# The intermediate y goes through memory as the transposed block: 128-byte pieces out, 1 KB rows back

## The chip, the cores and the metric

The kernel runs on the 8 cores of one Trainium2 chip. Each core takes two of the sixteen sequences and works alone; nothing is exchanged between cores. The time of an execution is the device time of the slowest core, in microseconds. The names of the engines: TensorE (PE; its weight loads are PEld), VectorE (DVE), ScalarE (ACT), GpSimd (POOL), and SyncE (SP), which only issues DMAs.

## The reference, cut to what matters

```python
# layer 1: linear attention over sequences of 1024 tokens, D = 512, 16 heads
qkv = x @ Wqkv.T + bqkv
q, k = rope(rmsnorm(q, gq)), rope(rmsnorm(k, gk));  qf, kf = relu(q), relu(k)
vk   = einsum('bhlp,bhld->bhpd', [v, 1], kf)            # sums over the sequence
attn = (vk qf)[:-1] / ((vk qf)[-1] + EPS_LIN)
y    = layernorm(x + rmsnorm(attn @ Wout.T + bout, gout))
# layer 2: channel mix
y_prev = y shifted by one token (zeros at a sequence's start)
xr = mu_r * y + (1 - mu_r) * y_prev;   xk = mu_k * y + (1 - mu_k) * y_prev
out = layernorm(y + sigmoid(xr @ W_r.T) * (square(relu(xk @ W_k.T)) @ W_v.T))
```

All products are float32 to nearly full precision: each operand is split into a high and a low part, and a product is three matmuls (high x high, low x high, high x low).

## The kernel before, in words

A core has 2048 tokens in 16 tiles of 128 (`TILES`), and in the channel mix 8 blocks of two tiles (`BT = 2`, `BLOCKS = 8`, `BLK = 256`). The program is written out by slots s. In slots 0 to 15 a slot does the q, k, v products of tile s and, 9 slots later, the attention output of tile s - 9. From slot 16 (`MIX_START`) two slots make a block of the channel mix: block b has its key product and one receptance product in the first, its value products in the second slot. The attention tail of the last 9 tiles runs beside it, up to slot 24. Each engine has its own list of instructions in program order, and waits on semaphores; nothing reorders them at run time.

The two layers want y in different layouts. `y_write` (L792, ScalarE) makes y with tokens on the partitions; the mix wants channels on the partitions and tokens along the row (`yT`, part of `area`), with the token before the block in column 0. The way there, per tile t, is:

- `y_transpose` (L1066, VectorE, 12 slots after the tile's first products) transposes y in squares of 32 x 32 into `y_blocks`. There is one `y_blocks`, so it waits until the DMAs of tile t - 1 have landed (`y_out`).
- `y_leave` (L314, SyncE) writes `y_blocks` to `y_mid` in memory, in four DMAs of 64 KB, after `d_yb`, the transpose.
- `y_return` (L328, SyncE) reads a tile of `y_mid` back into `yT` in four DMAs of 64 KB. It waits until its tile's leave has landed, and until `yT`'s half is free. It stands in slot 15 for block 0, in slot 16 for block 1, and in each second slot for the block two further on, right behind the leave of that block's second tile.

`before_part` (L760, ScalarE) and `mixed` (L1086, VectorE) then make xk and xr from `yT`; each splits into high (`mixed_high`, L772) and low (`mixed_low`, L1093 on VectorE for xk, L1367 on GpSimd for xr). These are TensorE's operands in `key_product` (psum_q, L404 to L407) and `receptance_product` (psum_k). `gated` (L1105), `z_residual` (L1109) and `z_stats` (L1054) work on the value product's result.

In VectorE's list of a second slot `y_transpose` stands ahead of `mixed_low(b + 1, 0)`. Two transposes of a block thus follow each other with one slot between them.

SyncE's list in slot 15 has the returns of block 0, then eight weight loads of 256 KB (L371, L373: the receptance and value weights), then the leave of tile 3. SyncE takes its list in order; while it waits for a semaphore, everything behind stands. `x_res` (L364) are the rows of x for the residual, `out` (L383) the results.

Of the kernel before, what the change touches and what calls it, by code (L numbers as in the profile page):

```python
# [28 lines left out]
F32 = mybir.dt.float32  # L29
F32R = mybir.dt.float32r  # L30

P = 128
# [19 lines left out]
def postnorm_layer(nc, x, x_T, w_kqv, b_kqv, g_kq, w_out, b_out, g_out, w_ffn, mu_rk,  # L52
# [3 lines left out]
    KC = D // P  # L56
# [4 lines left out]
    TILES = TOKENS // P  # L61
# [3 lines left out]
    BT = 2  # L65
    BLK = BT * P
    BLOCKS = TILES // BT
# [5 lines left out]
    Y_RING = 10  # L73
    SQ_SIDE = 32
    GROUPS = P // SQ_SIDE
    Y_BACK = 16 * BT * GROUPS
    LAST = TILES - 1
    HALVES = [slice(0, D // 2), slice(D // 2, D)]

    y_mid = nc.dram_tensor("y_mid", (TILES, GROUPS, GROUPS, SQ_SIDE, KC * SQ_SIDE), F32, kind="Internal").ap()  # L80

    ctx = ExitStack()

    def sb(name, shape, dt=F32):
        return ctx.enter_context(nc.sbuf_tensor(name, shape, dt))
# [24 lines left out]
    with ctx:  # L110
# [42 lines left out]
        yT = cut([P, 2, KC, BLK + 1])  # L153
# [22 lines left out]
        ones = sb("ones", [P, P])  # L176
        ones_r = sb("ones_r", [P, D], F32R)
        y = sb("y", [P, Y_RING, D])
        y_blocks = sb("y_blocks", [P, GROUPS, KC * SQ_SIDE])
        mu = sb("mu", [P, 2, KC])  # L180
        mu_rest = sb("mu_rest", [P, 2, KC])
        half = sb("half", [P, 2])
# [67 lines left out]
        d_yb, y_out, y_back = sem("d_yb"), sem("y_out"), [sem("y_back0"), sem("y_back1")]  # L250
# [38 lines left out]
        @block.sync  # L289
        def _(sp):  # L290
            def load_x(s):
                if s >= 2:
                    sp.wait_ge(d_x, s - 1)
                sp.dma_start(xT_in[:, s % 2], x_T[s]).then_inc(x_loaded[s % 2], 16)

            def load_w(w, chunks=range(KC)):
                for c in chunks:
                    sp.dma_start(w_stage[w][c], w_kqv[c * P:(c + 1) * P, w * D:(w + 1) * D]) \
                        .then_inc(w_in[w][c], 16)

            def load_bias(w):
                sp.dma_start(bias_kqv[:, w], b_kqv[:, w]).then_inc(bias_in[w], 16)

            def load_gain(w):
                sp.dma_start(gain_kq[:, w], g_kq[:, w]).then_inc(gain_in[w], 16)

            def mix_weights(which, c):
                return w_ffn[(which * KC + c) * P:(which * KC + c + 1) * P, :]

            def y_leave(t):  # L310

                sp.wait_ge(d_yb, t + 1)
                for j in range(GROUPS):
                    sp.dma_start(y_mid[t, :, j], y_blocks[:, j]).then_inc(y_out, 16)  # L314

            def y_return(t):

                b, i = divmod(t, BT)
                sp.wait_ge(y_out, 16 * GROUPS * (t + 1))
                if b == 0:  # L320
                    sp.wait_ge(d_x, TILES)
                elif b == 1:
                    sp.wait_ge(p_kr, TILES)
                need(sp, d_m, 2 * KC * (b - 1))
                need(sp, p_c, b)
                for g in range(GROUPS):
                    first = 1 + i * P + g * SQ_SIDE
                    sp.dma_start(yT[:, b % 2, :, first:first + SQ_SIDE],  # L328
                                 y_mid[t, g].rearrange("j f (c t) -> (j f) c t", t=SQ_SIDE)).then_inc(y_back[b % 2], 16)

            sp.dma_start(bias_row, b_kqv[0:1, WK]).then_inc(row_in, 16)
            load_x(0)
            load_w(WK)
            load_x(1)
            load_w(WQ, [0])
            load_bias(WQ)
            load_w(WQ, [1, 2, 3])
            load_w(WV)
            load_bias(WV)
            load_gain(WK)  # L340
            sp.dma_start(cos_t[:, :, :], rope_cos).then_inc(const_in, 16)
            sp.dma_start(sin_t[:, :, :], rope_sin).then_inc(const_in, 16)
            load_x(2)
            load_bias(WK)
            load_gain(WQ)
            sp.dma_start(ident[:, :], identity).then_inc(out_in, 16)
            sp.dma_start(bias_o[:, :], b_out).then_inc(out_in, 16)
            sp.dma_start(gain_o[:, :], g_out).then_inc(out_in, 16)
            sp.dma_start(mu[:, :, :], mu_rk).then_inc(out_in, 16)

            for s in range(SLOTS):
                if 0 < s and s + 2 < TILES:
                    load_x(s + 2)
                if s == 1:
                    sp.wait_ge(d_w[WK], KC)
                    for c in range(KC):
                        sp.dma_start(key_stage[c], mix_weights(1, c)).then_inc(key_in, 16)
                if s == 2:
                    for c in range(KC):
                        sp.dma_start(wo[:, c], w_out[c * P:(c + 1) * P, :]).then_inc(wo_in, 16)  # L360
                n = attn_tile(s)
                if n is not None:
                    need(sp, p_h, n - 1)
                    sp.dma_start(x_res[:, n % 2, :], x[n * P:(n + 1) * P, :]).then_inc(res_loaded[n % 2], 16)  # L364
                if s == MIX_START - 1:
                    for t in range(BT):
                        y_return(t)
                if s == TILES - 1:
                    sp.wait_ge(d_qs, REC_AFTER)
                    for c in range(KC):  # L370
                        sp.dma_start(rec_stage[c], mix_weights(0, c)).then_inc(rec_in, 16)  # L371
                    for c in range(KC):
                        sp.dma_start(val_stage[c], mix_weights(2, c)).then_inc(val_in, 16)  # L373
                if within(s - Y_LAG, TILES) is not None:
                    y_leave(s - Y_LAG)
                b, second = mix_slot(s)
                if s == MIX_START or (second and 0 <= b < BLOCKS - 2):
                    for t in range(BT):
                        y_return(BT * (b + 1 + second) + t)
                t = within(s - MIX_START - 1, TILES)  # L380
                if t is not None and t < LAST:
                    sp.wait_ge(a_zo, t + 1)
                    sp.dma_start(out[t * P:(t + 1) * P, :], z_out[:, t % 2, :]).then_inc(stored[t % 2], 16)  # L383
            for h, cols in enumerate(HALVES):
                sp.wait_ge(d_zo, h + 1)
                sp.dma_start(out[LAST * P:, cols], z_out[:, LAST % 2, cols]).then_inc(stored[LAST % 2], 16)
            sp.wait_ge(stored[0], 16 * (TILES // 2))
            sp.wait_ge(stored[1], 16 * (TILES // 2 + 1))
# [565 lines left out]
        def _(dve):  # L954
# [107 lines left out]
            def y_transpose(t):  # L1062

                dve.wait_ge(a_yw, t + 1)
                need(dve, y_out, 16 * GROUPS * t)
                nc.vector.transpose(  # L1066
                    y_blocks[:, :, :].rearrange("p j (c t) -> p c j t", t=SQ_SIDE),
                    y[:, t % Y_RING, :].rearrange("p (c j f) -> p c j f", j=GROUPS, f=SQ_SIDE)).then_inc(d_yb, 1)

            def mixed(b, i):  # L1070
# [424 lines left out]
```

## Time and profile before

| | us |
|---|---|
| three timed runs | 362.31, 364.35, 364.81 (median 364.35) |
| the profiled execution | 362.73 |
| its span, slowest core (core 1) | 360.6 |
| TensorE busy | 344.5 (96%) |
| VectorE busy | 272.5 (76%) |
| ScalarE busy | 226.7 (63%) |
| GpSimd busy | 174.1 (48%) |
| DMA, share of 16 engines | 31.5% |
| DMA packets | 54947, of them 35585 under 512 bytes |

The profiled execution's 362.73 us are its span and 2.1 us around it. It lies inside the spread of the three timed runs and 1.6 us below their median. Busy time of TensorE is the time in which a matmul was under way; they overlap, so what counts is how long none was. All times below are in us from the start of the span of core 1, the slowest. L numbers are lines of the kernel before.

### The profile page before, as it was taken

The numbers are of one execution on the slowest core, as the hardware profiler recorded it, in microseconds if no ns is written. First come the engines' busy times: TensorE is split into PE (matmuls) and PEld (weight loads), VectorE is DVE, ScalarE is ACT, GpSimd is POOL, SyncE is SP. The second block draws the span as 40 slices with busy tenths as digits, with TensorE's granted clock in tenths as the row PEclk, the third lists the DMA queues.
The fourth block names the chain that finished last, engine by engine and source line by source line (L and its number), as shares of the span: only waits on it lengthen the run. The fifth ranks groups of instructions, "written<-read, shape, count | busy, mean of one in ns | idle before, by whom it ended". The sixth has DMA issues, their size and how long they took to land.

```text
span 360.6 us, 6460 instructions; the slowest of 8 cores (358.7 to 360.6 us)
## 1 busy us (share of the span) xinstructions
PE 344.5 (96%) x2167; PEld 283.5 (79%) x2167; DVE 272.5 (76%) x470; ACT 226.7 (63%) x462; POOL 174.1 (48%) x280
## 2 busy tenths in 40 slices
PE   7999999999999999999999999999999998978993
PEld 5787888887677888888677898988888878867983
DVE  3768655555889888986799999999999657464645
ACT  4867566557566565654977685584884865746641
POOL 2037744444336657657663285484572763205222
PEclk9999999999999999999999999999999998999999
DMA  6995001112102131137405152423424413233011
GB/s 180 309 324 179 31 32 30 31 29 60 58 3 58 61 87 31 41 81 175 145 1 103 47 114 62 96 80 93 96 57 119 105 57 75 58 97 67 31 54 63
DMA packets 54947, 30.84 MB, mean 86 GB/s; under 512 B 35585, under 2 KB 44417, under 8 KB 54914
## 3 DMA queue, kind: packets, MB, share of 16 engines
q1 hardware_dynamic: 54914, 30.43, 31.5%
q8 instruction: 17, 0.28, 0.3%
q14 instruction: 16, 0.13, 0.1%
HBM read 22.03 MB, written 8.39 MB: 84 GB/s over the span
## 4 chain that ended last, share of the span: by engine, by line
PE 47%; DVE 26%; issue 7%; DMA 5%; POOL 5%; ACT 4%; SPq 4%; DVEq 0%; POOLq 0%; ACTq 0%
PE psum_k L404 5%; DVE area L1086 4%; PE psum_k L407 4%; PE psum_k L406 4%; PE psum_q L404 4%; PE psum_q L406 4%; PE psum_q L407 4%; PE psum_v L404 4%; PE psum_v L406 3%; PE psum_v L407 3%; DVE stats L1054 3%; DVE q_prod L1018 3%; PE psum_o L404 2%; DVE area_r L1098 2%; DMA y_mid<-y_blocks 2%
## 5 line engine op out<-in xcount | busy, mean ns | idle before, releaser
L1273 POOL TENSOR_TENSOR area<-area 128x256 f32<-128x256 f32 x32 | 24.1, 774 | 50.1 <-DVE area L988 50.1
L1330 POOL TENSOR_SCALAR var_eps<-mean_var 128x1 f32<-128x1 f32 x32 | 10.8, 337 | 75.9 <-DVE mean_var L1056 73.5
L404 PE MATMUL psum_q<-wa_hi,key_hi 128*128 128x256 f32 x128 | 37.4, 292 | 5.2 <-DVE wa_lo L1093 5.2
L772 ACT ACTIVATE wa_hi<-area 128x512 fp32r<-128x512 f32 x32 | 19.6, 626 | 29.3 <-DVE area L1086 29.3
L404 PE MATMUL psum_v<-wa_hi,area_r 128*128 128x512 f32 (+1 forms) x92 | 36.9, 401 | 0.0
L406 PE MATMUL psum_q<-wa_lo,key_hi 128*128 128x256 f32 x128 | 36.8, 287 | 0.0
L407 PE MATMUL psum_q<-wa_hi,key_lo 128*128 128x256 f32 x128 | 36.7, 287 | 0.0
L406 PE MATMUL psum_v<-wa_lo,area_r 128*128 128x512 f32 (+1 forms) x92 | 35.5, 386 | 0.0
L407 PE MATMUL psum_v<-wa_hi,area_r 128*128 128x512 f32 (+1 forms) x92 | 35.4, 385 | 0.0
L404 PEld LDWEIGHTS psum_q<-wa_hi,key_hi 128*128 128x128 f32 x128 | 25.1, 196 | 6.5 <-issue 6.5
L1273 POOL TENSOR_TENSOR q_ring<-area 128x256 f32<-128x256 f32 x32 | 23.9, 767 | 13.0 <-DVE area L988 13.0
L1325 POOL TENSOR_TENSOR h_sum<-h_sum,x_res 128x512 f32<-128x512 f32 x16 | 22.5, 1406 | 11.2 <-DVE h_sum L1049 11.2
L1086 DVE SCALAR_TENSOR_TENSOR area<-area,mu 128x256 f32<-128x256 f32 x64 | 26.8, 475 | 0.0
L404 PE MATMUL psum_k<-wa_hi,area_r 128*128 128x512 f32 x64 | 25.4, 397 | 1.4 <-DVE wa_lo L958 1.4
L760 ACT ACTIVATE area<-area,mu_rest 128x256 f32<-128x256 f32 x56 | 24.5, 499 | 3.4 <-DMA area<-y_mid 3.4
L404 PE MATMUL psum_k<-wa_hi 128*128 128x512 f32 x64 | 25.1, 393 | 1.3 <-POOL wa_lo L1367 1.3
L1098 DVE TENSOR_TENSOR area_r<-area,area_r 128x512 fp32r<-128x512 f32 x16 | 15.9, 991 | 13.6 <-ACT area L783 13.6
L404 PE MATMUL psum_o<-fold_hi,qT_hi 128*128 128x512 f32 x64 | 25.8, 403 | 0.1
L404 PE MATMUL psum_q<-wa_hi,area_r 128*128 128x512 f32 x64 | 25.4, 397 | 0.0
L406 PEld LDWEIGHTS psum_q<-wa_lo,key_hi 128*128 128x128 f32 x128 | 25.2, 197 | 0.1
L407 PEld LDWEIGHTS psum_q<-wa_hi,key_lo 128*128 128x128 f32 x128 | 25.1, 196 | 0.0
L406 PE MATMUL psum_o<-fold_lo,qT_hi 128*128 128x512 f32 x64 | 25.0, 390 | 0.0
(184 smaller groups left out, 1046.6 us busy)
## 6 DMA issues: line engine op xcount, KB each, us to landing
area<-x_T SPq DMA_DIRECT2D x16, 256.0 KB, 2.7
x_res<-x SPq DMA_DIRECT2D x16, 256.0 KB, 3.2
y_mid<-y_blocks SPq DMA_DIRECT2D x64, 64.0 KB
area<-y_mid SPq DMA_DIRECT2D x64, 64.0 KB, 2.8
out<-area SPq DMA_DIRECT2D x15, 256.0 KB, 2.7
y<-w_kqv SPq DMA_DIRECT2D x8, 256.0 KB, 6.6
y<-w_ffn SPq DMA_DIRECT2D x6, 256.0 KB, 8.5
q_ring<-w_kqv SPq DMA_DIRECT2D x4, 256.0 KB, 8.3
```

Of the source, the lines that this page charges most:

```text
L404: nc.tensor.matmul(psum, lhs_hi(c), rhs_hi(c), start=(c == 0 and not onto), stop=False, skip_group_check=onto)
L406: nc.tensor.matmul(psum, lhs_hi(c), rhs_lo(c), start=False, stop=False, skip_group_check=onto)
L407: last = nc.tensor.matmul(psum, lhs_lo(c), rhs_hi(c), start=False, stop=(c == KC - 1), skip_group_check=onto)
L760: nc.scalar.activation((mix_k, mix_r)[i // KC][:, c], yT[:, b % 2, c, 0:BLK], ACT.Copy, scale=mu_rest[:, 1 - i // KC, c:c + 1]).then_inc(a ...
L772: nc.scalar.activation(hi[:, c:c + 2], mix[:, c:c + 2], ACT.Copy).then_inc(a_m, 1)
L1018: nc.vector.scalar_tensor_tensor(out=q_prod[:, :], in0=q, scalar=0.0, in1=k_sum[:, n // TB, :], op0=ALU.max, op1=ALU.mult).then_inc(d_pr, 1)
L1054: nc.vector.bn_stats(stats[:, place, 0, :], src).then_inc(stats_done, 1)
L1086: nc.vector.scalar_tensor_tensor(out=mix, in0=y_part, scalar=mu[:, 1 - i // KC, c:c + 1], in1=rest, op0=ALU.mult, op1=ALU.add).then_inc(d_ ...
L1098: nc.vector.tensor_tensor(uT_lo[:, 2 * i:2 * i + 2], act_u[:, i], f32(uT_hi[:, 2 * i:2 * i + 2]), ALU.subtract).then_inc(d_ul, 1)
L1273: last = nc.gpsimd.tensor_tensor(parts[0][:, :, side], parts[1][:, :, side], parts[2][:, :, 1 - side], ALU.add)
L1325: nc.gpsimd.tensor_tensor(h_sum[:, n % 2, :], h_sum[:, n % 2, :], x_res[:, n % 2, :], ALU.add) \
L1330: nc.gpsimd.tensor_scalar(var_eps[:, place, n:n + 1], mean_var[:, place, n, 1:2], LN_EPS, None, ALU.add).then_inc(eps_added, 1)
```

## The change

`y_mid` becomes one array per block that holds what `yT` holds: 32 x 4 x 4 x 256, for the channel f within a square, the chunk c of 128 channels, the square j within the chunk, and the block's 256 tokens. `y_blocks` keeps c, j and the tokens in that order on each partition, so the transpose writes it from end to end.

A leave is still four DMAs, now one for each group g of 32 tokens: it reads 32 partitions with 2 KB each, and writes 512 pieces of 128 bytes (32 tokens of one channel), 1 KB apart. Before, each of the four wrote 128 rows of 512 bytes.

A return is now of a block: four DMAs, one for each j, each of 128 KB into 32 partitions, 4 rows of 1 KB to a partition. Before it was eight DMAs for a block, each with 512 pieces of 128 bytes. It waits for the leaves of all tiles up to the block's second, where before the first tile's four waited for that tile alone. `Y_BACK` halves from 128 to 64 accordingly.

```diff
-    Y_BACK = 16 * BT * GROUPS
+    Y_BACK = 16 * GROUPS
-    y_mid = nc.dram_tensor("y_mid", (TILES, GROUPS, GROUPS, SQ_SIDE, KC * SQ_SIDE), F32, kind="Internal").ap()
+    y_mid = nc.dram_tensor("y_mid", (BLOCKS, SQ_SIDE, KC, GROUPS, BLK), F32, kind="Internal").ap()
...
-        y_blocks = sb("y_blocks", [P, GROUPS, KC * SQ_SIDE])
+        y_blocks = sb("y_blocks", [P, KC, GROUPS, SQ_SIDE])
...
             def y_leave(t):
 
                 sp.wait_ge(d_yb, t + 1)
-                for j in range(GROUPS):
-                    sp.dma_start(y_mid[t, :, j], y_blocks[:, j]).then_inc(y_out, 16)
-
-            def y_return(t):
-
                 b, i = divmod(t, BT)
-                sp.wait_ge(y_out, 16 * GROUPS * (t + 1))
+                for g in range(GROUPS):
+                    first = i * P + g * SQ_SIDE
+                    sp.dma_start(y_mid[b, :, :, :, first:first + SQ_SIDE],
+                                 y_blocks[g * SQ_SIDE:(g + 1) * SQ_SIDE]).then_inc(y_out, 16)
+
+            def y_return(b):
+
+                sp.wait_ge(y_out, 16 * GROUPS * BT * (b + 1))
...
-                for g in range(GROUPS):
-                    first = 1 + i * P + g * SQ_SIDE
-                    sp.dma_start(yT[:, b % 2, :, first:first + SQ_SIDE],
-                                 y_mid[t, g].rearrange("j f (c t) -> (j f) c t", t=SQ_SIDE)).then_inc(y_back[b % 2], 16)
+                for j in range(GROUPS):
+                    sp.dma_start(yT[j * SQ_SIDE:(j + 1) * SQ_SIDE, b % 2, :, 1:BLK + 1],
+                                 y_mid[b, :, :, j]).then_inc(y_back[b % 2], 16)
...
                 if s == MIX_START - 1:
-                    for t in range(BT):
-                        y_return(t)
+                    y_return(0)
...
                 if s == MIX_START or (second and 0 <= b < BLOCKS - 2):
-                    for t in range(BT):
-                        y_return(BT * (b + 1 + second) + t)
+                    y_return(b + 1 + second)
...
                 nc.vector.transpose(
-                    y_blocks[:, :, :].rearrange("p j (c t) -> p c j t", t=SQ_SIDE),
+                    y_blocks[:, :, :, :],
                     y[:, t % Y_RING, :].rearrange("p (c j f) -> p c j f", j=GROUPS, f=SQ_SIDE)).then_inc(d_yb, 1)
```

SyncE's list at slots 14 to 16, before. A row is the line, the DMA's destination and source, the shape, and how often:

```order
L314 DMA y_mid<-y_blocks 4x32x128 x4
L364 DMA x_res<-x 128x512
L328 DMA area<-y_mid 128x4x32 x8
L371 DMA y<-w_ffn 128x512 x2
L371 DMA q_ring<-w_ffn 128x512 x2
L373 DMA area<-w_ffn 128x512 x4
L314 DMA y_mid<-y_blocks 4x32x128 x4
L364 DMA x_res<-x 128x512
```

And the same place now:

```order
L316 DMA y_mid<-y_blocks 512x1x32 x4
L365 DMA x_res<-x 128x512
L329 DMA area<-y_mid 32x4x256 x4
L371 DMA y<-w_ffn 128x512 x2
L371 DMA q_ring<-w_ffn 128x512 x2
L373 DMA area<-w_ffn 128x512 x4
L316 DMA y_mid<-y_blocks 512x1x32 x4
L365 DMA x_res<-x 128x512
```

Four DMAs stand ahead of the weight loads instead of eight; the destination of a leave is counted as 512 pieces where it began with 4 groups. Everything else keeps its place. The lists of the other engines are those of before.

## Rows read from the trace of the kernel before

**Rows 1.** Spans of the cores: us from first to last instruction, granted TensorE clock.

```profile
core 1: 360.6 us, clock 0.995
```

**Rows 2.** The page, busy us (share of the span) xinstructions.

```profile
PE 344.5 (96%) x2167; PEld 283.5 (79%) x2167; DVE 272.5 (76%) x470; ACT 226.7 (63%) x462; POOL 174.1 (48%) x280
```

**Rows 3.** Timeline of PE: start, us, instruction, [idle before <-what ended it].

```profile
174.15 0.46 PE L439 MATMUL psum_kv<-area 128*32 128x33 f32 x32 [0.33 <-ACT area L709]
...
194.94 0.50 PE L404 MATMUL psum_kv<-wa_hi,area_r 128*128 128x512 f32 x1 [0.49 <-DVE wa_lo L963]
...
299.09 0.55 PE L404 MATMUL psum_q<-wa_hi,key_hi 128*128 128x256 f32 x1 [2.35 <-DVE wa_lo L1093]
...
319.67 0.36 PE L404 MATMUL psum_q<-wa_hi,key_hi 128*128 128x256 f32 x1 [2.21 <-DVE wa_lo L1093]
...
326.94 0.47 PE L404 MATMUL psum_k<-wa_hi 128*128 128x512 f32 x1 [1.29 <-POOL wa_lo L1367]
```

**Rows 4.** Timeline of DVE, the late stage.

```profile
297.66 0.71 DVE L1066 STREAM_TRANSPOSE y_blocks<-y 128x512 f32<-128x512 f32 x1 [2.39 <-DMA y_mid<-y_blocks]
...
318.24 0.71 DVE L1066 STREAM_TRANSPOSE y_blocks<-y 128x512 f32<-128x512 f32 x1 [5.48 <-DMA y_mid<-y_blocks]
```

**Rows 5.** The chain that ended last, 290 to 320: start, us, what.

```profile
292.33 0.56 SPq L314
...
294.11 3.46 DMA y_mid<-y_blocks
...
298.29 1.25 DVE wa_lo L1093 x2
...
312.13 0.64 DVE y_blocks L1066
```

**Rows 6.** DMAs from and to `y_mid`: ns of an issue min/median/max, waiters, landing.

```profile
L314 SPq DMA_DIRECT2D y_mid<-y_blocks x64: 503/542/1075, 126.8 to 320.7; - x64
L328 SPq DMA_DIRECT2D area<-y_mid x64: 518/615/1420, 157.1 to 325.9; - x64
...
  DVE y_blocks L1066: 7.9, 2
...
DMA to landing us min/median/max: 2.4/2.8/3.4
```

**Rows 7.** Timeline of DVE, the two transposes of one steady block.

```profile
219.75 0.69 DVE L1066 STREAM_TRANSPOSE y_blocks<-y 128x512 f32<-128x512 f32 x1
...
226.09 0.70 DVE L1066 STREAM_TRANSPOSE y_blocks<-y 128x512 f32<-128x512 f32 x1
```

**Rows 8.** Timeline of SyncE's issues.

```profile
138.73 2.25 SPq L314 DMA_DIRECT2D y_mid<-y_blocks  x4
...
156.60 0.33 SPq L364 DMA_DIRECT2D x_res<-x  x1
157.06 6.98 SPq L328 DMA_DIRECT2D area<-y_mid  x8
...
220.47 2.33 SPq L314 DMA_DIRECT2D y_mid<-y_blocks  x4
...
312.79 2.31 SPq L314 DMA_DIRECT2D y_mid<-y_blocks  x4
...
318.98 2.24 SPq L314 DMA_DIRECT2D y_mid<-y_blocks  x4
321.33 5.16 SPq L328 DMA_DIRECT2D area<-y_mid  x8
```

**Rows 9.** DMA: 138 to 144 in 40 slices; packets of 139.8-143.2; of 193.2-195.2.

```profile
DMA  0000000000000222222222322222222222000030
...
q1 hardware_dynamic: 528, 0.26, 27.0%
...
q1 hardware_dynamic: 1682, 0.21, 66.8%
```

**Rows 10.** Timeline of ACT, two waits for DMAs.

```profile
171.85 1.16 ACT L635 ACTIVATE wa_hi<-y 128x512 fp32r<-128x512 f32 x2 [2.79 <-DMA q_ring<-w_ffn]
...
328.33 1.71 ACT L760 ACTIVATE area<-area,mu_rest 128x256 f32<-128x256 f32 x4 [0.24 <-DMA area<-y_mid]
```

## The prediction

> **What bounds the kernel now.** I read the spans of the cores first: the slowest is core 1 with 360.6 us, at a granted clock of 0.995 [rows 1]. Then the busy times: TensorE is at work for 344.5 us [rows 2]. So TensorE has about 16 us of gaps, and only what closes or opens one of them moves the end. The order of TensorE's instructions is where I looked next for the gaps that DMA can touch [rows 3]: 0.33 us at 174.15, 0.49 at 194.94, then 2.35 us at 299.09 and 2.21 us at 319.67 and 1.29 us at 326.94. The two long ones are ended by VectorE's `wa_lo` L1093, which is `mixed_low`.
>
> VectorE's own order says why it was late [rows 4]. Right ahead of each of these `mixed_low`, in the code of the second slot, stands a transpose (L1066) that had waited for a DMA that empties `y_blocks`: 2.39 us before 297.66, 5.48 us before 318.24. There is one `y_blocks`, so the transpose of tile 13 needs the leave of tile 12 landed, and 15 needs 14. The chain of waits goes exactly this way [rows 5]: transpose, four issues, 3.46 us of DMA, transpose, `mixed_low`. From there it runs on through VectorE and GpSimd to the transpose at 312.13, so a leave that lands earlier by x moves that point by x, and the same happens a second time. The waits by form show that nothing else waits for a leave: 7.9 us in 2 times [rows 6].
>
> In the stage before, second transposes follow first ones after 6.34 us (219.75 and 226.09, the pattern of three blocks) and wait for nothing: the leave is hidden there, with little to spare [rows 7].
>
> **The leave, before.** First issue to the next transpose's start: 292.33 to 297.66 = 5.33 us, and 312.79 to 318.24 = 5.45 us [rows 4, 5]. Its parts: the packets begin about 1.2 us after the first issue (138.73; the slices of 0.15 us from 138 fill from the 13th) and end about 143.2 [rows 8, 9]. During them the DMA share is 0.27 of 16 engines, so only four work: 0.27 x 16 x 3.4 us over 528 packets is 27.8 ns for a packet of 512 bytes, and four DMAs of 128 pieces put 128 on each of four engines: 3.5 us. 1.2 + 3.5 = 4.7, which leaves 0.65 us to the release.
>
> **The leave, after.** Pieces of 128 bytes, 512 to a DMA, four DMAs. The nearest rows are the returns of before, which also move 512 pieces of 128 bytes: their issue takes 615 ns against the leave's 542 [rows 6], the share of the engines in the middle of them is 0.668 over all sixteen, and 0.668 x 16 x 2.0 us over 1682 packets is 12.7 ns a packet [rows 9]. They go from memory into SBUF, and mine go the other way: that is the unknown. If it costs the same, one DMA is 32 pieces on each of 16 engines, 0.41 us, less than an issue, so the issues set the pace. Eight took 5.16 us [rows 8], 0.64 each: the fourth begins at 3 x 0.64 = 1.9 us and lands 2.6 us later (the returns' 2.4 to 2.8 at the median) [rows 6]. That is 4.5 us after the first issue, against 5.4: x = 0.9 to 1.0. Bounds: by packets alone 1.9 + 1.2 + 0.41 + 0.65 = 4.2, x = 1.2 to 1.3; and if a piece costs as much as the old 512 bytes, 1.2 + 128 x 27.8 ns + 0.65 = 5.4, x = 0. I take 1.0, from the returns' landing, since it holds issue and receipt together. The slowest end, beyond this, is a rival.
>
> That sixteen engines carry the new leave I take from its rows: 32 partitions against 512 pieces, as the 128 of the returns, where the old destination began with 4 (the order rows in the part on the change). The Trainium skill, DMA: Bandwidth & Descriptors, section on why a DMA increments its semaphore by 16, says the engines are the largest number up to 16 that divides both slowest dimensions; the 0.27 of the old leave agrees.
>
> **The sum.** Twice x = 2.0 us, from 2.35 + 2.21 us of gaps, so neither is used up. The gap at 326.94 stays: it waits for GpSimd, behind the same VectorE chain, which moves with the rest.
>
> The **transition** gives a little. SyncE issues the first block's eight returns from 157.06 to 164.04, and only then eight weight loads of 256 KB [rows 8]; ScalarE stands 2.79 us for them until 171.85 [rows 10], and TensorE 0.33 us for ScalarE's features behind it [rows 3]. Four returns instead of eight, each 0.33 us (a 128-row load) to 0.62 us [rows 8, 6], take 1.3 to 2.5 us. The weights go out 4.5 to 5.7 us sooner, ScalarE's wait goes, and TensorE's own products are late next. Gain 0.3, bounds 0 and 0.3.
>
> **The return** costs nothing that I can see. SyncE now stands behind the second leave until it has landed (T + 4.5 from its first issue at T) instead of issuing at T + 2.35. Before, the last return landed with ScalarE's L760 at 328.33, T = 318.98: T + 9.35 [rows 8, 10]. Now: 4.5 + 3 issues of 0.33 to 0.62 + 2.8, T + 8.3 to 9.2. If each of the four, into 32 partitions alone, lands as late as the slowest return did, 3.4 us, it is T + 9.8: 0.4 us late at worst, where TensorE has just begun a stretch without a gap. Queued behind SyncE's wait are `x_res` and `out`; before they stood behind 5.16 us of issues, so they go out about 1 us sooner. The transpose writes its tile whole instead of in strides; its 0.71 us [rows 4] can hardly fall, and I count zero.
>
> Total 2.0 + 0.3 = 2.3 us. The profiled execution took 362.7, the three timed runs 362.3, 364.35 and 364.8; it lies 1.6 below their median. The mean of all four is 363.6, and I subtract from that: **361.3 us**. From the profiled one alone it would be 360.4, from the median 362.05.
>
> **Rivals.**
> *A, the gain is larger (0.17).* A leave lands as fast as its packets allow, x = 1.3 to 1.5, and both small gaps of the transition close, 0.33 + 0.49 us. 3.0 + 0.8 = 3.8 us: 359.8. For it: the packet sum. Against it: no return landed in under 2.4 us.
> *B, no gain (0.17).* A piece costs what 512 bytes cost, x = 0, or something else takes the place in the late gaps. Only the transition's 0.3 us: 363.3.
> *C, slower (0.16).* A write of 128 bytes to memory costs a read and a write of 512, 2 x 27.8 = 55.6 ns. 128 of them are 7.1 us; the leave lands at 1.2 + 7.1 + 0.65 = 9.0, x = -3.6. The transpose waits in the stage before too: 0.72 us from transpose to first issue [rows 7, 8] and 9.0 make 9.7 against 6.34, 3.4 us in each of three blocks, where VectorE has no idle time to give. 10.2 + 7.2 - 0.3 = 17 us: 380.6. It begins to decide at (6.34 - 0.72 - 1.85) / 128 = 29 ns a piece, and a piece at 35 ns gives 3 x 0.7 + 2 x 0.9 - 0.3 = 3.6 us: 367.2. Nothing in this trace writes 128 bytes to memory, so nothing excludes it. The Trainium skill, the same page's Specifications, says that below 512 bytes a transfer does read-modify-write. By that rule C is the case; the one place where the trace has such pieces, the returns' 12.7 ns, is less than half of the 512-byte packet and does not show it, but they are written to SBUF.
> *D, the new leave stays on four engines (0.02):* 512 x 12.7 ns = 6.5 us, landing at 8.35, x = -2.9, and 2.7 us in each of the three blocks: 363.6 + 5.8 + 8.1 - 0.3 = 377.
> My forecast has 0.48.
>
> **Range and chances.** A change of 1% is about 3.6 us and what a measurement of this kernel can tell from none. Faster by more: A at its better part and the upper tail of my own case, 0.22. Slower by more: C and D, 0.18. Within: 0.60. The range takes in my case, A, B and C up to pieces of 35 ns: 358.3 to 367.2; outside are C at its full price and D (about 0.12) and a gain beyond A, in which the late gaps close whole, 2.35 + 2.21 us (0.05).
>
> **What would show it.** Two waits of the transpose for `y_mid<-y_blocks`, at about 1.4 and 4.5 us instead of 2.39 and 5.48, and TensorE's gaps before `psum_q` at 1.3 and 1.2; 32 returns instead of 64; packets under 512 bytes still some 33 thousand; ScalarE's wait for `q_ring<-w_ffn` gone; the issue of a leave near 0.6 us; a DMA share well above 0.27 while one runs. Wrong would be: more than two waits of that transpose (C), a share that stays at 0.27 (D), or gaps that stay while the waits shrink (something else is late).

## The result, and the profile after

The changed kernel took 362.12 us (median of 18 runs; kernel before, beside it: 363.92), a ratio of 0.9951 with a 95% interval of 0.9936 to 0.9966: half a per cent faster. The prediction was 361.3 us, about 2.3 us of gain; 1.8 us were measured, with 18 runs of each. In a few runs here and below the cores of one die ran at a lower clock and the whole took some per cent longer; the ratios leave those out. The profiled execution took 362.2 us.

The span of the slowest core, as [rows 1], then three lines of the page, as [rows 2]. The last of them is the DMA queue that carries instructions; its packets come up again in experiment 9:

```profile
core 4: 360.0 us, clock 0.996
...
PE 344.3 (96%) x2167; PEld 282.5 (78%) x2167; DVE 271.9 (76%) x470; ACT 226.7 (63%) x462; POOL 175.3 (49%) x280
...
DMA packets 51106, 30.83 MB, mean 86 GB/s; under 512 B 35841, under 2 KB 40577, under 8 KB 51074
...
q8 instruction: 17, 0.28, 0.3%
```

The engines work as long as before. The timeline of VectorE (start, us, instruction, idle before it and what ended it) shows the transposes that wait for a leave, and that of tile 14 between them, as [rows 4]; the line numbers have moved by one or two:

```profile
228.09 0.71 DVE L1065 STREAM_TRANSPOSE y_blocks<-y 128x512 f32<-128x512 f32 x1 [1.99 <-DMA y_mid<-y_blocks]
...
298.76 0.71 DVE L1065 STREAM_TRANSPOSE y_blocks<-y 128x512 f32<-128x512 f32 x1 [1.50 <-DMA y_mid<-y_blocks]
...
312.22 0.70 DVE L1065 STREAM_TRANSPOSE y_blocks<-y 128x512 f32<-128x512 f32 x1
...
317.32 0.71 DVE L1065 STREAM_TRANSPOSE y_blocks<-y 128x512 f32<-128x512 f32 x1 [4.40 <-DMA y_mid<-y_blocks]
```

The two late waits fell from 2.39 and 5.48 to 1.50 and 4.40 us. A third one, 1.99 us for tile 7, is new. TensorE's gaps behind them, as [rows 3]:

```profile
231.70 0.35 PE L403 MATMUL psum_q<-wa_hi,key_hi 128*128 128x256 f32 x1 [0.84 <-DVE wa_lo L1092]
...
300.19 0.36 PE L403 MATMUL psum_q<-wa_hi,key_hi 128*128 128x256 f32 x1 [1.46 <-DVE wa_lo L1092]
...
307.08 0.47 PE L403 MATMUL psum_k<-wa_hi 128*128 128x512 f32 x1 [0.91 <-POOL wa_lo L1366]
...
318.75 0.36 PE L403 MATMUL psum_q<-wa_hi,key_hi 128*128 128x256 f32 x1 [0.24 <-DVE wa_lo L1092]
...
326.02 0.47 PE L403 MATMUL psum_k<-wa_hi 128*128 128x512 f32 x1 [1.29 <-POOL wa_lo L1366]
```

SyncE's issues of the last block, as [rows 8]; then its DMAs of `y_mid` (ns of an issue), who waited for them, and, from the view of L329 alone, how long the returns took to land, as [rows 6]:

```profile
312.95 2.59 SPq L316 DMA_DIRECT2D y_mid<-y_blocks  x4
...
318.06 4.39 SPq L316 DMA_DIRECT2D y_mid<-y_blocks  x4
324.07 2.50 SPq L329 DMA_DIRECT2D area<-y_mid  x4
```

```profile
L316 SPq DMA_DIRECT2D y_mid<-y_blocks x64: 555/628/2450, 127.8 to 320.0; - x64
L329 SPq DMA_DIRECT2D area<-y_mid x32: 577/598/602, 158.0 to 326.0; - x32
...
  DVE y_blocks L1065: 7.9, 3
  ACT area L759: 6.1, 3
...
DMA to landing us min/median/max: 2.8/3.6/5.4
```

And the DMA page of the stretch from 313 to 315.5, which holds only pieces of the leave of tile 14, as [rows 9]:

```profile
DMA  0000000000000000000489989972015898889600
...
DMA packets 1056, 0.13 MB, mean 52 GB/s; under 512 B 1056, under 2 KB 1056, under 8 KB 1056
...
q1 hardware_dynamic: 1056, 0.13, 34.1%
```

**Where the 1.8 us came from.** From the first issue of a leave to the next transpose it is now 294.33 to 298.76 = 4.43 us and 312.95 to 317.32 = 4.37 us, against 5.33 and 5.45: 0.90 and 1.08 us each. Between them lies a third gain. From the waiting transpose of tile 13 (297.66 [rows 4]) to that of tile 14 before took 14.39 us, after takes 312.22 - 298.76 = 13.46: 0.93 us less, which the prediction did not have. Tile 14 before:

```profile
312.05 0.71 DVE L1066 STREAM_TRANSPOSE y_blocks<-y 128x512 f32<-128x512 f32 x1
```

That is TensorE's clock. Before, the products behind the 2.35 us gap ran at half rate; the windows of core 1 (length; busy us and counts of PE, PEld, DVE, ACT and POOL; then the granted clock, DMA share, GB/s), before and after:

```profile
299.00:303.00 4.00, 3.91 (x21) 3.94 (x22) 3.97 (x8) 1.87 (x3) 0.00 (x0) 0.61 0.33 82
```

```profile
300.00:304.00 4.00, 3.73 (x31) 3.76 (x32) 3.96 (x9) 1.70 (x3) 0.00 (x0) 1.00 0.43 66
```

A granted clock of 0.61 as a mean over 4 us holds 1.2 GHz for most of it; 256-column products then start 0.21 us apart instead of 0.12 (299.44, 299.65, 299.87 against 302.30, 302.42, 302.53 in the timeline of before). Thirteen of those steps cost 13 x 0.09 = 1.2 us. In before five of the eight cores (1, 2, 3, 5 and 7) had this behind their gap of 2.1 to 2.4 us; in after, behind gaps of 1.3 to 1.6 us, none had. The other three cores of before (0, 4 and 6) kept a granted clock of 1.00 behind gaps of 2.10 to 2.21 us, so the length of the gap alone does not decide it. They also give the price. In these three the transposes of tiles 13 and 14 are 13.45 us apart, as in after; in the five with the half clock it is 14.39 to 14.56. Core 0 of before:

```profile
297.53 0.71 DVE L1066 STREAM_TRANSPOSE y_blocks<-y 128x512 f32<-128x512 f32 x1 [2.20 <-DMA y_mid<-y_blocks]
...
310.98 0.71 DVE L1066 STREAM_TRANSPOSE y_blocks<-y 128x512 f32<-128x512 f32 x1
```

So from the transpose of tile 12 to that of tile 15 the slowest core won 0.90 + 0.93 + 1.08 = 2.9 us. Of the rest of its span, the first transpose came 0.96 us later (127.03 instead of 126.07), which lies ahead of all that was changed. The transition between the transposes of tiles 3 and 4 took 0.15 us less. The new wait made the spacing of tiles 6 and 7 7.52 us instead of 6.34, 1.18 more. The stretch behind the transpose of tile 15 took 0.32 us more. That leaves 2.9 - 0.96 + 0.15 - 1.18 - 0.32 = 0.6, the difference of the two spans, 360.6 and 360.0. Without the start it is 1.6 us, near the 1.8 us of the 18 runs; that the difference in the start is chance, and absent from the medians, is likely but not shown.

### The profile page after: what moved, and what is told of

It is laid out like the page before. It is cut to its first block, busy times and chain, and to the rows that moved or that the text cites. A ratio compares the mean times of both kernels' runs of the same rounds, so it can differ in the third digit from the quotient of the medians.

```text
span 360.0 us, 6420 instructions; the slowest of 8 cores (356.6 to 360.0 us)
## 1 busy us (share of the span) xinstructions
PE 344.3 (96%) x2167; PEld 282.5 (78%) x2167; DVE 271.9 (76%) x470; ACT 226.7 (63%) x462; POOL 175.3 (49%) x280
## 4 chain that ended last, share of the span: by engine, by line
PE 50%; DVE 26%; issue 7%; DMA 5%; ACT 5%; POOL 4%; SPq 2%; DVEq 0%; POOLq 0%; ACTq 0%
PE psum_k L403 5%; PE psum_k L406 5%; PE psum_k L405 5%; DVE area L1085 4%; PE psum_q L403 4%; PE psum_q L406 4%; PE psum_q L405 4%; PE psum_v L403 4%; PE psum_v L405 4%; PE psum_v L406 4%; DVE stats L1053 3%; DMA y_mid<-y_blocks 3%; DMA area<-x_T 2%; DVE q_prod L1017 2%; PE psum_o L403 2%
## 5 line engine op out<-in xcount | busy, mean ns | idle before, releaser
L1329 POOL TENSOR_SCALAR var_eps<-mean_var 128x1 f32<-128x1 f32 x32 | 11.1, 348 | 70.9 <-DVE mean_var L1055 68.5
L1324 POOL TENSOR_TENSOR h_sum<-h_sum,x_res 128x512 f32<-128x512 f32 x16 | 23.1, 1441 | 11.2 <-DVE h_sum L1048 11.2
L403 PE MATMUL psum_o<-fold_hi,qT_hi 128*128 128x512 f32 x64 | 25.7, 402 | 0.1
L405 PE MATMUL psum_k<-wa_lo,wa_hi 128*128 128x512 f32 x64 | 25.0, 390 | 0.0
L406 PE MATMUL psum_k<-wa_hi,wa_lo 128*128 128x512 f32 x64 | 24.9, 390 | 0.0
```

The costliest lines, as they stand in the source:

```text
L403: nc.tensor.matmul(psum, lhs_hi(c), rhs_hi(c), start=(c == 0 and not onto), stop=False, skip_group_check=onto)
L405: nc.tensor.matmul(psum, lhs_hi(c), rhs_lo(c), start=False, stop=False, skip_group_check=onto)
L406: last = nc.tensor.matmul(psum, lhs_lo(c), rhs_hi(c), start=False, stop=(c == KC - 1), skip_group_check=onto)
L1324: nc.gpsimd.tensor_tensor(h_sum[:, n % 2, :], h_sum[:, n % 2, :], x_res[:, n % 2, :], ALU.add) \
L1329: nc.gpsimd.tensor_scalar(var_eps[:, place, n:n + 1], mean_var[:, place, n, 1:2], LN_EPS, None, ALU.add).then_inc(eps_added, 1)
```

## The experiments

Every ratio is against the kernel before, run on the same chip beside it. The diffs are cut to the lines that matter.

**1. Only the number of engines (`old_spread`).** The old layout and the old eight returns; each DMA of a leave now takes 32 partitions and goes out in 128 pieces of 512 bytes.

```diff
-                for j in range(GROUPS):
-                    sp.dma_start(y_mid[t, :, j], y_blocks[:, j]).then_inc(y_out, 16)
+                for g in range(GROUPS):
+                    sp.dma_start(y_mid[t, g].rearrange("j f w -> f j w"),
+                                 y_blocks[g * SQ_SIDE:(g + 1) * SQ_SIDE]).then_inc(y_out, 16)
```

> The kernel before, but each of a leave's four DMAs takes the 32 partitions of one group of tokens and writes 128 pieces of 512 bytes to the same places of y_mid: old layout, old returns, 16 engines instead of 4. Theory (spreading over the engines and the time of an issue set the leave, the piece of 128 bytes is only bearable): an issue takes 0.33 to 0.45 us, the four 1.3 to 1.8, a DMA has 8 pieces on an engine; the leave lands 3.5 to 3.9 us after its first issue instead of 5.3, the transposes wait 0.7 and 3.8 us instead of 2.4 and 5.5, TensorE's late gaps shrink to about 0.7 and 0.4 us, ratio to before 0.990 to 0.992, better than the change's 0.995. Rival (the number of engines is not what counts, issue and receipt are): an issue stays at 0.54 us, landing at 4.5 us, ratio 0.995, as the change. Rival 2 (the new layout or its returns made the gain): ratio 1.000.

Measured: 359.65 us, 0.9899 [0.986, 0.9938]. The transposes, from VectorE's timeline, and the leave's issue:

```profile
295.64 0.71 DVE L1067 STREAM_TRANSPOSE y_blocks<-y 128x512 f32<-128x512 f32 x1 [0.31 <-DMA y_mid<-y_blocks]
...
313.04 0.71 DVE L1067 STREAM_TRANSPOSE y_blocks<-y 128x512 f32<-128x512 f32 x1 [3.24 <-DMA y_mid<-y_blocks]
```

```profile
L314 SPq DMA_DIRECT2D y_mid<-y_blocks x64: 302/442/737, 127.0 to 315.1; - x64
```

The leave takes 3.2 us from its first issue to the next transpose (292.40 to 295.64, 309.83 to 313.04), against 5.4 before and 4.4 after, and less than the 3.5 to 3.9 expected. TensorE's gaps are 0.28 us and none. What helped is that all 16 engines carry it. The 1.2 us by which the change's leave is longer belong to its 128-byte pieces: three issues of 0.63 instead of 0.44 us make 0.6 of it, and the rest lies in four times the packets and the landing, which no run separates. The six runs lie between 357.24 and 361.61 us, far more apart than the change's; experiment 7 shows a possible reason.

**2. Only the layout, without the large returns (`new_eight_returns`).** The changed kernel, with eight returns of rows of 512 bytes to a block instead of four of 1 KB.

```diff
-                    sp.dma_start(yT[j * SQ_SIDE:(j + 1) * SQ_SIDE, b % 2, :, 1:BLK + 1],
-                                 y_mid[b, :, :, j]).then_inc(y_back[b % 2], 16)
+                    sp.dma_start(yT[j * SQ_SIDE:(j + 1) * SQ_SIDE, b % 2, :, 1 + i * P:1 + (i + 1) * P],
+                                 y_mid[b, :, :, j, i * P:(i + 1) * P]).then_inc(y_back[b % 2], 16)
```

> The changed kernel, but with a return by tile again: eight DMAs a block with rows of 512 bytes, each tile's four behind that tile's leave. Theory (all of the gain is the leave's; the returns are off the path): ratio to before 0.995 as the change, the same waits of the late transposes (1.5 and 4.4 us); ScalarE waits again for the weights in slot 15, 2 to 2.8 us, which costs TensorE 0.0 to 0.3 us. Rival (four returns instead of eight are part of the gain): ratio 0.997 to 1.000.

Measured: 0.9941 [0.9922, 0.9961], not told apart from the change's 0.9951. The late waits are the change's, 1.46 and 4.44 us. But ScalarE's wait for weights in the transition is back, and larger than the 2.79 us of before, and TensorE stands 1.20 us behind it:

```profile
172.80 1.15 ACT L637 ACTIVATE wa_hi<-y 128x512 fp32r<-128x512 f32 x2 [3.67 <-DMA q_ring<-w_ffn]
```

So the merged returns do what was forecast of them. In this run's eight cores the transposes of tiles 3 and 4 are 25.5 to 26.7 us apart, in four of them 0.5 to 1.0 us more than the 25.7 of the change. That does not show in the time; here only one core waits before tile 7, 0.48 us, which may make up for it.

**3 and 4. The wait itself taken away (`old_two_blocks`, `new_two_blocks`).** A second place for the transposed tile, in a buffer that is free by then (`wo`), for odd tiles from 5 on, with a semaphore for each place; no transpose needs the leave just ahead of it. Once on the kernel before, once on the changed one (the core of the first):

```diff
+        def y_parts(t):
+            return wo[:, 0].rearrange("p (j w) -> p j w", j=GROUPS) if t % 2 and t > 4 else y_blocks[:, :, :]
...
-                need(dve, y_out, 16 * GROUPS * t)
+                before = t - 1 if t < 5 else t - 2
+                need(dve, y_out[before % 2], 16 * GROUPS * (before // 2 + 1))
```

> The kernel before with a second y_blocks for the odd tiles from tile 5 on, in wo, which nobody reads by then: the transpose no longer waits for the leave of the tile before. Leaves and returns are those of before. Theory (the leave acts on the end only through the one y_blocks): no transpose waits in the late stage, TensorE's gaps of 2.35 and 2.21 us close to under 0.3, ratio 0.987 to 0.989. Rival (ScalarE's high part or the value product would be late next, and take the place): half of the gaps stays, ratio 0.993 to 0.996.

> The changed kernel with the same second y_blocks. Theory (the change's gain is the earlier landing of the leave and nothing else): with the wait gone it is as fast as the kernel before with two, ratio 0.987 to 0.989, within 0.2% of it, and the new wait of the transpose near 228 us with TensorE's 0.84 us gap is gone too. Rival (the block return also gives something): 0.2 to 0.4% faster than the kernel before with two. Rival 2 (the block return, which stands behind the whole leave, costs something that the gain of the leave hid): 0.2 to 0.5% slower than it, with ScalarE waiting over 3 us for returns at the last blocks.

Measured: 356.49 us, 0.9821 [0.9801, 0.984], the fastest of all, and 357.17 us, 0.9838 [0.9819, 0.9857]. In neither does a transpose wait for a leave. TensorE's timeline of `old_two_blocks` has one gap left between 290 and 332:

```profile
303.38 0.47 PE L408 MATMUL psum_k<-wa_hi 128*128 128x512 f32 x1 [0.91 <-POOL wa_lo L1372]
```

That is more than the 4 to 5 us expected: besides 2.35 and 2.21 us the gap of 1.29 us, which is behind the same chain, went, the one of 0.91 us came (before, it stands only in the three cores without the half clock, 0.90 to 0.91 us), and the 1.2 us of half clock went: 2.35 + 2.21 + 1.29 - 0.91 + 1.2 = 6.1, with a median difference of 6.4. Once the wait is gone nothing of the change helps any more; by the medians it loses 0.7 us. The trace names a place for 0.57 of it. ScalarE waits for the last return in the changed kernel, where `old_two_blocks` has 0.82 us,

```profile
325.45 1.72 ACT L764 ACTIVATE area<-area,mu_rest 128x256 f32<-128x256 f32 x4 [3.00 <-DMA area<-y_mid]
```

and TensorE's next series of `psum_kv` products starts at 340.49 instead of 339.92. The intervals of the two kernels overlap; experiment 7 settles it by the traces.

**5. The clock by itself (`old_filled`).** The kernel before, with eight idle products in the late gaps, so that TensorE is not idle while it waits.

```diff
+                    if b in (5, 6):
+                        pe.wait_ge(d_qT, TILES)
+                        for _ in range(8):
+                            nc.tensor.matmul(psum_t[:, :], ones_r[:, 0:P], ones_r[:, :], start=True, stop=True)
```

> The kernel before, with eight matmuls (1.8 us) on an unused bank ahead of the key products of blocks 5 and 6, in the two long gaps of TensorE. They compute nothing that is used. In the trace of before five of the eight cores had their TensorE clock at half for 3.4 us from about 299 us, right behind the gap of 2.35 us; a step of the 256-column matmuls took 0.21 us there instead of 0.12; in the changed kernel no core had it. Theory (part of the change's gain is the clock that the shorter gap keeps): no core falls to half clock near 299 us, the waits for the leave stay at 2.3 and 5.4 us, and the kernel is about 1 us faster, ratio 0.996 to 0.998. Rival (the lower clock costs nothing at the end): ratio 1.000 or above, since the matmuls may come late in a core whose gap is short.

Measured: 361.95 us against 362.70 beside it, 0.9987 [0.9975, 0.9999]. The waits for the leave stay, 2.07 and 4.97 us, and no core is below a granted clock of 1.00 from 299 to 303; in core 2, the slowest:

```profile
299.00:303.00 4.00, 3.87 (x31) 3.46 (x30) 3.97 (x9) 1.36 (x3) 0.00 (x0) 1.00 0.26 67
```

Nor is it one execution: in 36 runs of the kernel before beside the experiments, 123 of 288 cores have a mean clock of at most 0.988; in the 12 runs of this one none of 96 has, and in the 18 of the changed kernel none of 144. So the half clock comes with the idle gap. The time gains 0.5 to 0.75 us, less than the 1 us expected, and its interval reaches almost to nothing; the traces put the cost in a core that has it at 0.9 to 1.1 us (the spacings of 13.45 and 14.39 to 14.56 above).

**6. The leave made twice as dear (`new_double_leave`).** The changed kernel, each DMA of a leave sent also to a second tensor.

```diff
+                    for there in (y_copy, y_mid):
+                        sp.dma_start(there[b, :, :, :, first:first + SQ_SIDE],
+                                     y_blocks[g * SQ_SIDE:(g + 1) * SQ_SIDE]).then_inc(y_out, 16)
```

> The changed kernel, each leave's four DMAs doubled: the same pieces also go to a second array that nobody reads, and the transposes and returns wait for both. Theory (one y_blocks; the transpose waits where the leave takes longer than the distance of two transposes, 6.34 - 0.72 = 5.6 us): eight issues of 0.64 us, the leave lands 7.0 us after its first issue instead of 4.4; the transposes of tiles 7, 9 and 11 wait about 1.4 us each where they waited nothing or only for tile 7, the late ones 4.1 and 7.0 us; 3 x 1.4 + 2 x 2.6 = 9.4 us more than the change, some clock lost too, ratio to before 1.020 to 1.026. Rival (TensorE has slack in the steady blocks and hides these waits): only the two late ones count, 5.2 us, ratio 1.008 to 1.012.

Measured: 376.62 us, 1.0374 [1.0343, 1.0405]. The waits came as forecast, 1.36, 1.83, 1.28, 4.04 and 7.12 us:

```profile
  DVE y_blocks L1067: 15.6, 5
```

The time did not: 13.9 us more than before instead of the 7 to 9 expected. In core 2, the slowest, TensorE's gaps were 2.39 us at 257.10, 4.00 at 305.79 and 5.43 at 329.56, and behind each the clock was at half; its mean is 0.960, and the window behind the second gap reads

```profile
305.80:309.80 4.00, 4.00 (x21) 4.00 (x22) 3.93 (x9) 1.97 (x3) 0.00 (x0) 0.59 0.56 85
```

Against core 4 of the changed kernel this core loses 8.8 us in the five spacings that hold a wait. It loses 2.5 us more between the transposes of tiles 13 and 14 and 3.9 us behind that of tile 15, where no transpose waits and the clock is at half. A sum over waits alone misses these 6.4 us.

**7 and 8. Other pairs (`new_two_eight`, `old_spread_two_blocks`).** Experiment 4 with the eight returns of experiment 2; experiment 1 with the second place of experiment 3.

> The changed layout with a second y_blocks and returns by tile, eight DMAs a block with rows of 512 bytes. The kernel with two y_blocks was 356.5 us in the old layout and 357.2 in the new one; in the new one ScalarE waited 3.0 us for the last block's return and TensorE's last products ran 0.6 us later. Theory (the return of a whole block, which SyncE may issue only when the second leave has landed, is late there and costs this 0.6 us): the wait of ScalarE falls to about 1 to 2 us, and the time to 356.5 us, ratio 0.982. Rival (the leave of 128-byte pieces, or scatter, makes the difference): it stays at 357.2, ratio 0.984. Rival 2 (eight returns ahead of the weight loads cost again what new_eight_returns lost at 175 us, a gap of 1.2 us of TensorE): above 357.5, 0.985.

> Old layout and returns, leave over 16 engines in pieces of 512 bytes, and the second y_blocks. Theory (with two y_blocks the leave's duration is off the path): as old_two_blocks, ratio 0.982, within 0.2%. Rival (an earlier leave lets the last returns start earlier, and ScalarE's waits of 1.6 and 0.8 us for them count): 0.2 to 0.4% faster than old_two_blocks.

Measured: 357.12 us, 0.9868 [0.9832, 0.9904], and 357.9 us, 0.9872 [0.9846, 0.9898]. Neither beats `old_two_blocks`. The first had single runs from 356.3 to 360.7 us and is inconclusive in time. Its traces are not: from the transpose of tile 13 to the end its cores take 59.0 us (58.95 to 59.12), as those of `old_two_blocks` (59.1) and `old_spread_two_blocks` (59.1) do, while those of `new_two_blocks` take 59.6 (59.29 to 60.23). It differs from `new_two_blocks` only in the returns. So the return of a whole block costs 0.6 us in the mean and 1.2 at most, once no transpose waits; the layout and its small pieces cost nothing there.

Its slowest core also has the clearest row on the returns that stand ahead of the weights:

```profile
174.72 1.15 ACT L641 ACTIVATE wa_hi<-y 128x512 fp32r<-128x512 f32 x2 [5.69 <-DMA q_ring<-w_ffn]
```

and in that core a TensorE gap of 3.24 us at 177.02, with a granted clock of 0.58 from 177 to 181. The transposes of tiles 3 and 4 are 30.25 us apart there instead of 25.72, 4.5 us lost, and its span of 358.6 us is 3.7 above that of any other core. The wait for these weights was, in the slowest core of each, 1.5 to 5.7 us in the four kernels that pair a leave over 16 engines with eight returns, 1.3 to 2.8 us in the three with the leave on four engines, and none with four returns (0.18 us with the doubled leave). Why it varies so much with the spread leave stays open.

This fits the times of the runs. The four kernels with a spread leave and eight returns scatter by 2.6 to 4.4 us, `old_two_blocks` and `new_two_blocks` by 0.9 and 0.5, the changed kernel by 1.7. So the four returns may be what keeps the changed kernel clear of a rare long wait; it is not shown, since only this one trace locates such a loss and experiment 9, with four returns, scatters by 3.1.

**9 and 10. The new wait at 228 us (`new_fetch_earlier`, `new_short_residual`).** In the six cores of after in which the transpose of tile 7 waits (0.34 to 1.99 us), a packet of 16 KB of the instruction queue starts between 223.5 and 225.2; of the two that do not wait, core 2 has it at 219.5, and core 0 at 224.8, for 0.95 us (core 6 waits 1.06 us with one of 1.00). DMA from 221 to 227.5, core 4:

```profile
q1 hardware_dynamic: 2384, 0.76, 57.4%
q8 instruction: 1, 0.02, 1.5%
```

1.5% of 16 engines over 6.5 us is 1.6 us on one engine. There are 17 such packets, and TensorE has 2 x 2167 instructions, 255 to a packet: they look like its program. Experiment 9 moves them, with idle products at the start of the changed kernel:

```diff
+            for _ in range(52):
+                nc.tensor.matmul(psum_t[:, 0:64], ones_r[:, 0:P], ones_r[:, 0:64], start=True, stop=True)
```

> The changed kernel, with 52 idle products of 64 columns into psum_t at TensorE's start, so that its instruction stream is 104 instructions longer there and each 16 KB packet of the instruction queue comes about 9 us earlier against the work (the packets are about 22 us apart; in the profiled core one began at 225.2, in the middle of the leave of tile 6). Theory 1, such a packet holds the last pieces of a leave on one of the 16 DMA engines and makes the 1.99 us wait of the transpose of tile 7: no core has a packet of 16 KB between 221 and 228, the wait before that transpose is gone in all eight cores (it was 0.34 to 1.99 us in six), and TensorE's gap of 0.84 us behind it too. Theory 2, the load of x_res, 256 KB, issued 0.7 us after the leave shares the engines with it and holds it: the wait stays, at 0.3 to 2 us in most cores. Theory 3, the leave itself is slow there: the same as theory 2. The late waits (1.4 and 4.4 us) may change by up to 1.5 us where a packet now falls on a leave. Time: the idle products cost 0 to 2 us at the start, so the time itself tells little; 0.995 to 1.003 against the kernel before by any of them.

Experiment 10 shortens the other transfer that is near, the load of `x_res`. From tile 4 on it leaves out all rows of the residual but one, so its results are not those of the layer:

```diff
+                    rows = P if n < 4 else 1
+                    sp.dma_start(x_res[0:rows, n % 2, :], x[n * P:n * P + rows, :]).then_inc(res_loaded[n % 2], 16)
```

> The changed kernel, with x_res loaded as a single row of 2 KB instead of 256 KB for tiles 4 and later (the residual of those tiles is left out but for that row). Theory 1, instruction packet: the wait before the transpose of tile 7 stays, 0.3 to 2 us in most cores where a 16 KB packet falls between 221 and 228. Theory 2, x_res: the wait is gone or below 0.3 us in all eight cores, TensorE's gap of 0.84 us with it, and the time falls by about 0.8 us, ratio 0.992 to 0.994. Theory 3, the leave itself: the wait stays in the same cores.

Measured for 9: the packets now start at 214.8 to 216.7 and 237 to 239, and in all eight cores the transpose of tile 7 waits for nothing; core 4 of its timeline, where it waited 1.99 us:

```profile
231.47 0.71 DVE L1067 STREAM_TRANSPOSE y_blocks<-y 128x512 f32<-128x512 f32 x1
```

The late waits are untouched (1.32 to 1.52 and 4.31 to 4.53 us over the cores). And the last block changed too. In after every core has such a packet between 316.6 and 320.1, and in seven of them SyncE needs 3.1 to 4.5 us for the four issues of the last leave; in experiment 9 it needs 2.54 to 2.57 in all eight. ScalarE's wait for the last return was 0.93 to 4.40 us and is now 0.18 to 0.27 in five cores and 2.0 to 2.1 in three, for which no cause was found. In core 1:

```profile
322.34 2.54 SPq L316 DMA_DIRECT2D y_mid<-y_blocks  x4
326.56 2.46 SPq L329 DMA_DIRECT2D area<-y_mid  x4
```

```profile
331.63 1.71 ACT L761 ACTIVATE area<-area,mu_rest 128x256 f32<-128x256 f32 x4 [0.18 <-DMA area<-y_mid]
```

Its time, 1.0124 [1.0074, 1.0175], missed what was expected: the 52 products took 6.34 us at the start, not 0 to 2, and the mean clock of the first 20 us was 0.83 to 0.91 over the cores, against 0.91 to 1.00 in after. It says nothing on the packets.

Measured for 10: the wait stays in three cores, 1.12, 0.40 and 1.14 us, all three with a packet at 223.4 to 223.6; three more with a packet at 223.0 to 223.3 have none. 0.993 [0.9909, 0.9951]. So the residual's load is not needed for the wait, and in neither kernel does a core wait without a packet near. The waits are fewer and shorter than in after (six cores, up to 1.99 us), but so is the number of cores with a packet at 223.4 or later, three instead of seven; how much the load adds is not shown. Theory 1 held in both.

## Why the prediction was right, and where it missed

**The leave (x = 1.0 from 4.5 us): right.** 4.43 and 4.37 us, x = 0.90 and 1.08. Its working was right too: an issue of 0.628 us (0.64 taken), a landing of 2.3 us at its median (2.6 taken), and the issues, not the packets, set the pace: the slices from 313 fall to zero between two DMAs.

**A piece of 128 bytes: right, so rival C falls.** 0.341 x 16 x 2.5 us over 1056 packets is 12.9 ns a packet into memory, against 12.7 in the other direction and the 29 from which C was to decide. The Trainium skill, DMA: Bandwidth & Descriptors, Specifications, says that below 512 bytes a transfer does read-modify-write; if it does so here, no packet here shows the price of two of 27.8 ns. The measurement decides.

**Sixteen engines: right, so rival D falls.** The share reaches nine tenths in the slices above. The Trainium skill, the same page's section on why a DMA increments its semaphore by 16, gives this count, and experiment 1 shows it a second time.

**Twice x from TensorE's gaps: the sum was near, its terms were not.** The gaps were to be 1.3 and 1.2 us; they are 1.46 and 0.24, and a gap of 0.91 us at 307.08 is new, where in before's core 1 TensorE was late itself. The second is so small because the clock's gain falls into it: 2.21 - 1.08 - 0.93 = 0.20. The step that failed is that a gap was priced at its own length: the half clock behind it, 0.93 us in the profiled cores, was in the trace of before (a mean of 0.987 and 0.986 in cores 2 and 7, 0.61 in the window above) and was not used.

**"Nothing else waits for a leave", hidden in the steady stage: missed.** By the spacing 4.4 us against 6.34 is well hidden, and in cores without a packet in the way it is. The packet of the instruction queue, on one of the engines that now all carry the leave, made it 221.29 to 228.09 = 6.8 us in the slowest core; TensorE stood 0.84 us for it, and the transpose came 1.18 us later. Core 1, from which the prediction was read, showed no such wait before, but cores 0, 2, 3, 6 and 7 did: 0.23 to 0.68 us before the transposes of tiles 7, 9 or 11.

**The gap at 326.94 "stays": right for this change** (1.29 us again), but not for the reason that it is GpSimd's: experiment 3 closed it together with the wait.

**The transition, 0.3 us: mechanism right, size at most half.** ScalarE's wait for weights and TensorE's 0.33 us at 174.15 are gone; the gap at 195 is still 0.42. But that gap of 0.33 us stood in core 1 alone. Its transposes of tiles 3 and 4 were 25.89 us apart, in the other seven cores of before 25.7, and in all of after 25.7: 0.15 us in one core. Experiment 7 shows what it can be worth where the leave is spread, 4.5 us in one core.

**The return costs nothing, T + 8.3 to 9.2: missed.** In the eight cores of after it is T + 10.0 to 13.5, all beyond the worst case of 9.8; in core 4, 330.29 - 318.06 = T + 12.2. Two terms were too small. The returns landed 3.6 us after their issue at the median (2.8 taken, 3.4 at worst). And where a packet of instructions met SyncE's issues, these took up to 4.45 us instead of 2.55. Without such a packet, in experiment 9, it is 331.63 - 322.34 = T + 9.3 in core 1 and T + 9.3 to 9.4 in four others, T + 11.1 to 11.2 in three. The end of the kernel feels it little while the transposes before are late: behind the transpose of tile 15 the cores of before take 42.3 to 42.5 us, those of after 42.4 to 42.7, but core 2, whose ScalarE waits 4.40 us, 43.6. Without their wait it costs the 0.6 us of experiment 7. The issue stayed at 0.60 us, at the upper end of the 0.33 to 0.62.

**Together**, in the slowest cores: +2.0 of x, +0.15 of the transition and +0.93 of clock not foreseen, less the new wait's 1.18 and 0.32 of the late return, 1.6 us. The forecast of 2.3 us came near 1.8 by luck in part: the two large things that were missed, +0.93 and -1.18, have opposite signs.

## What to carry to other kernels

A wait for a transfer that empties a buffer is cured by a second buffer (0.982 here), and a faster transfer buys only a part of it (0.990 on 16 engines with 512-byte pieces, 0.995 with 128-byte ones), and nothing more once the second buffer is there. Price a gap of TensorE with what the granted clock does behind it, core by core, not with its own length alone. A transfer that is spread over all engines lands when the last of them is done: leave it more slack than its usual landing. Read all cores of the trace before, not the slowest alone: the half clock, the waits for a leave and the transition differ from core to core there.

## What the runs showed of the hardware that was not expected

- A single packet of 16 KB of the instruction queue takes 0.9 to 2.6 us of one DMA engine and comes every 9 to 32 us; where it meets a leave spread over 16 engines, the landing grows by up to 2.4 us (4.4 to 6.8) and the issues behind it by up to 1.9 us (2.55 to 4.45). With the packets moved by idle instructions (experiment 9) both were gone in all eight cores.
- A write of 128-byte pieces to memory costs 12.9 ns a packet, as a read of them does (12.7); half of a 512-byte packet (27.8).
- The clock fell behind gaps: behind gaps of 2.1 to 2.4 us TensorE was at 1.2 GHz in five of eight cores and stayed at 2.4 GHz in three, behind 1.3 to 1.6 us it fell in none, behind 2.39, 4.0 and 5.4 us (experiment 6) in the core that was read. Filled with idle products, the gap of 2 us left it at 2.4 GHz in all eight (experiment 5).
- The issue of a DMA on SyncE depends on its shape, little on its bytes: 128 pieces of 512 bytes took 0.44 us at the median over 16 engines and 0.54 over four [rows 6], 128 KB in rows of 1 KB into 32 partitions took 0.60, 64 KB in 512 pieces of 128 bytes 0.63.
- Returns of 128 KB into 32 partitions landed later than those of 64 KB into 128: 3.6 us after their issue at the median, against 2.8 for the DMAs of before [rows 6].
